# Softmax sums, maxima and side work of 16-wide attention heads, rearranged in an eight-stage fp32 kernel

## The chip, the cores and the metric

The kernel runs on one core of one Trainium2 chip. The metric is the device time of that core in microseconds (us), and the comparison is between the median of several runs of each kernel. TensorE is called PE below, VectorE DVE, ScalarE ACT, GpSimd POOL and SyncE SP.

## What is computed

An input x of 8 batches x 256 tokens x 256 channels passes through four attention blocks, each followed by a feed-forward block (dense, mixture of experts, tree, SwiGLU experts, ternary). All is float32. The change is in the shared attention code, which four of the stages run:

- a1: self attention with a causal mask put on after the softmax, 16 heads, 32 wide
- a2: the same with keys and values from a context of 128 channels, no mask, 16 heads, 32 wide
- b1 and b2: cross attention to the context, 16 heads, 16 wide (b2 with biases)

The reference of one such block, cut to the part that matters:

```python
q = jnp.einsum('bsc,hcd->bhsd', xn, wq)
k = jnp.einsum('btc,hcd->bhtd', yn, wk)
v = jnp.einsum('btc,hcd->bhtd', yn, wv)
a = jax.nn.softmax(jnp.einsum('bhsd,bhtd->bhst', q, k) * D ** (-0.5), axis=-1)
...
o = jnp.einsum('bhst,bhtd->bhsd', a, v)
```

For 16-wide heads D is 16, for the others 32. A fifth attention (one wide head) has code of its own and is not touched.

## The kernel before

**Tiling.** A batch has 256 queries and 256 keys. The 16 heads are taken in 4 groups m = 0 to 3 of four heads. Each head has a band of 32 partitions, so a group fills the 128 partitions; a 16-wide head fills half of its band and leaves 16 partitions (rows of q and k, columns of v) that hold zeros. The matmuls of a group are four small ones side by side in the array, one for each band.

**One group.** Its softmax is worked out twice over. `score` (L720) multiplies q by k with queries on the partitions, for one half i of the 256 queries at a time, into the left half of the PSUM tile `ps_unit`. `tops` (L602, DVE) takes the maximum over the keys, 128x1024 elements. `crown` (L728, PE) turns the maxima of both halves into rows. `lower` (L510, ACT) writes their negative to `minus_top`. `shift` then multiplies k by q with keys on the partitions (L738), into the right half of `ps_unit`, and adds the negative maxima with one more matmul for each head (L742). `exp` (L515, ACT) writes the exponentials to `probs`. `weigh_0` and `weigh_1` multiply them by a matrix of ones (L754, L772: the sums, into `ps_out[:, 1]`) and by v (L763, L776: the values, into `ps_out[:, 0]`). `invert` (L608) takes the reciprocal of the sums on DVE, `divide` (L612) multiplies. `quotient` (ACT), `mend` (POOL) and `send` (PE) split the result in a high and a low part and project it; `store` (L619, and L623 for a bias) adds it to x.

**What sets the order.** The order on each engine is written out by hand: every engine has a `body(b, first, last)` that is looped over the batches, and within it a loop over m. Group m+1 is scored while group m is shifted and exponentiated: score, tops, shift and exp of the two halves take turns on `ps_unit`, since PE doesn't write a bank of it that DVE or ACT still reads. All else of a batch has fixed places in this turn: `project` (q and k of a later group, into `ps_front`) and `make_qk` that copies them out (L496, or L493 with a bias), `project_v` and `make_v`, and for the batch after it the statistics `vary` (L564 to L572), `norm` (L578), the transposes `flip`, the copies `flip_out` on ACT (L469, L484) and `flip_low` on DVE (L588). In a1 `mask` (L381) multiplies probabilities by a triangle, half of them on DVE and half on POOL. On POOL `fetch.cut` splits the weights of the next stage. In b1, `Returns` brings back the rows of the experts: `ask` on POOL issues four indirect DMAs for a batch, and `add` on DVE (L1305) waits for them and adds them to x, as the first thing in `vary`.

Of the kernel before, what the change touches and what calls it, by code (L numbers as in the profile page):

```python
# [140 lines left out]
class Prefetch:  # L141
# [49 lines left out]
    def end(self):  # L191
        self.kit.w_split.end(self.passes)
        for landed in self.kit.w_landed:
# [4 lines left out]
           "ranked put w_high w_low_u w_low_d "  # L198
# [72 lines left out]
STEPS = {"base": 0, "full": 8, "count": 15, "w_lane": 30, "x_lane": 31, "moved": 32, "edge": 40, "back": 48}  # L271


def attention(kit, tag, heads_d, masked, kv, scale, own, pre, affine=None, ctx_affine=None,
# [8 lines left out]
    d = heads_d  # L283
    groups = HEADS // 4
# [6 lines left out]
    with ExitStack() as ctx:  # L291
# [17 lines left out]
        minus_top = work.take("minus_top", [P, S], F32R)  # L309
# [45 lines left out]
        set_up_v.begin(3 if d < 32 else 1)  # L355
# [45 lines left out]
        def _(pool):  # L401
# [61 lines left out]
        def _(act):  # L463
# [23 lines left out]
            def make_qk(b, w):  # L487
# [19 lines left out]
            def lower(b, w):  # L507
                act.wait_ge(crowned.sem, crowned.at(b, w + 1))
# [14 lines left out]
            def body(b, first, last):  # L523
                for m in range(groups):
# [5 lines left out]
                    if m < 2 or m == 3 and not last:  # L530
                        make_qk(b, m + 2)
# [5 lines left out]
                    if m == 2 and not last:  # L537
                        make_qk(b, m + 2)
# [12 lines left out]
        def _(dve):  # L551
            dve.memset(top[:, :, :], 0.0).then_inc(set_up_v.sem, 1)
            if d < 32:
                for h in range(2):
                    dve.memset(v[h][:, :, :, :], 0.0).then_inc(set_up_v.sem, 1)

            def vary(b):
                if returns:
                    returns.add(dve, b)
# [40 lines left out]
            def tops(b, w, i):  # L600
                dve.wait_ge(scored.sem, scored.at(b, 2 * w + i + 1))
                dve.tensor_reduce(top[:, i, :].rearrange("p (j r) -> p j r", r=32)[:, :, 0], ps_unit[:, :, 0:S],  # L602
                                  AX.X, ALU.max).then_inc(maxed.sem, 1)
# [22 lines left out]
            def body(b, first, last):  # L626
                for m in range(groups):
                    if m == 0 and not last:
                        vary(b + 1)
                    if m < 2:  # L630
                        make_v(b, m)
                    if m == 2:
                        if not first:
                            store(b - 1)
# [2953 lines left out]
```

## Time and profile before

| | us |
|---|---|
| median of 3 runs (2828.30 to 2841.01) | 2835.57 |
| the profiled execution | 2835.42 |
| its span, first to last instruction | 2833.6 |
| PE busy (82% of the span) | 2330.6 |
| DVE busy (61%) | 1732.5 |
| ACT busy (39%) | 1095.3 |
| POOL busy (20%) | 571.7 |
| mean granted TensorE clock | 0.926 |

PE's busy share is modelled and says little on its own, as matmuls overlap each other. What decides in a stage is read from the order of events in it: which wait ends last ahead of each step. The four attention stages that run the changed code lie at about 75 to 425 us (a1), 540 to 845 (a2), 1385 to 1740 (b1) and 2005 to 2320 (b2).

### The profile page before, as it was taken

How to read it: one execution, taken by the hardware profiler on the slowest of the kernel's cores; microseconds unless marked ns; L12 is line 12 of the kernel's file. 1: busy time of each engine (PE TensorE's matmuls, PEld its weight loads, DVE VectorE, ACT ScalarE, POOL GpSimd, SP SyncE). 2: the span in 40 equal slices, each digit the busy share in tenths (PEclk: the TensorE clock that was granted, in tenths of full speed). 3: DMA queues.
4: the chain of work that ended last, by engine and by line, in shares of the span. 5: the costliest groups of instructions: out<-in, count | busy, mean ns of one | idle time of the engine just before them, and what ended most of it. 6: DMA issues, size and time to landing. Idle time of an engine off the chain costs nothing. (4 is left out here: it accounts for less than half of the span.)

```text
span 2833.6 us, 53176 instructions
## 1 busy us (share of the span) xinstructions
PE 2330.6 (82%) x20216; PEld 1807.2 (64%) x20224; DVE 1732.5 (61%) x3122; ACT 1095.3 (39%) x1760; POOL 571.7 (20%) x691
## 2 busy tenths in 40 slices
PE   0788889899989978999788888999888888887454
PEld 0656659755558757999755556888655557776332
DVE  6455556556555467877455555776466647765675
ACT  0344335344435344666333333434234331113433
POOL 2233331122211143422123322001022210001100
PEclk9999999899989898999899998999799999998766
DMA  2111110000010124665100000000000000000000
GB/s 80 44 62 67 67 42 16 12 9 8 7 40 9 64 75 143 224 219 208 56 16 30 30 15 11 6 6 8 12 15 14 14 10 3 4 18 29 0 0 30
DMA packets 40462, 121.96 MB, mean 43 GB/s; under 512 B 5801, under 2 KB 20800, under 8 KB 31873
## 3 DMA queue, kind: packets, MB, share of 16 engines
q1 hardware_dynamic: 31728, 76.19, 7.7%
q0 software_dynamic: 8592, 43.85, 4.5%
q8 instruction: 94, 1.54, 0.2%
q14 instruction: 48, 0.39, 0.0%
HBM read 90.91 MB, written 29.10 MB: 42 GB/s over the span
## 5 line engine op out<-in xcount | busy, mean ns | idle before, releaser
L602 DVE TENSOR_REDUCE b_top<-b_ps_unit 128x4 f32<-128x1024 f32 x128 | 156.7, 1224 | 222.4 <-PE b_ps_unit L720 222.4
L602 DVE TENSOR_REDUCE a_top<-a_ps_unit 128x4 f32<-128x1024 f32 x128 | 156.8, 1225 | 191.7 <-PE a_ps_unit L720 191.7
L515 ACT ACTIVATE b_probs<-b_ps_unit 128x1024 f32<-128x1024 f32 x128 | 131.1, 1024 | 367.8 <-PE b_ps_unit L742 367.8
L515 ACT ACTIVATE a_probs<-a_ps_unit 128x1024 f32<-128x1024 f32 x128 | 131.4, 1027 | 312.1 <-PE a_ps_unit L742 312.1
L738 PE MATMUL b_ps_unit<-b_qk 32*128 32x256 f32 x1024 | 94.4, 438 | 63.6 <-DVE b_top L602 46.7
L424 POOL TENSOR_TENSOR b_o_lo<-b_o_one,b_o_hi 128x256 fp32r<-128x256 f32 x64 | 46.7, 729 | 455.6 <-ACT b_o_hi L521 455.6
L738 PE MATMUL a_ps_unit<-a_qk 32*128 32x256 f32 x1024 | 91.9, 428 | 48.7 <-DVE a_top L602 35.0
L608 DVE RECIPROCAL b_o_one<-b_ps_out 128x256 f32<-128x256 f32 x64 | 111.8, 1747 | 11.3 <-PE b_ps_out L776 11.3
L608 DVE RECIPROCAL a_o_one<-a_ps_out 128x256 f32<-128x256 f32 x64 | 111.8, 1747 | 9.1 <-PE a_ps_out L776 7.3
L424 POOL TENSOR_TENSOR a_o_lo<-a_o_one,a_o_hi 128x256 fp32r<-128x256 f32 x64 | 47.8, 746 | 338.6 <-ACT a_o_hi L521 338.6
L129 PE MATMUL experts_ps_h<-experts_x_t_hi,w_hi 128*128 128x256 f32 x368 | 107.8, 293 | 8.9 <-DVE experts_x_t_lo L2037 8.9
L720 PE MATMUL b_ps_unit<-b_qk 32*128 32x256 f32 x1024 | 97.6, 451 | 19.1 <-ACT b_qk L493 7.4
L720 PE MATMUL a_ps_unit<-a_qk 32*128 32x256 f32 x1024 | 92.6, 430 | 20.7 <-ACT a_qk L496 12.9
L738 PEld LDWEIGHTS b_ps_unit<-b_qk 32*128 32x128 f32 x1024 | 41.8, 188 | 104.2 <-DVE b_top L602 73.8
L129 PE MATMUL experts_ps_y<-w_hi,experts_hid_hi 128*128 128x256 f32 x368 | 104.2, 283 | 0.5 <-DVE experts_hid_lo L2056 0.5
L131 PE MATMUL experts_ps_y<-w_hi,experts_hid_lo 128*128 128x256 f32 x368 | 104.2, 283 | 0.0
L130 PE MATMUL experts_ps_y<-w_lo,experts_hid_hi 128*128 128x256 f32 x368 | 104.0, 283 | 0.0
L130 PE MATMUL experts_ps_h<-experts_x_t_lo,w_hi 128*128 128x256 f32 x368 | 103.8, 282 | 0.0
L171 POOL TENSOR_TENSOR w_lo<-raw,w_hi 128x256 fp32r<-128x256 f32 (+8 forms) x112 | 100.6, 898 | 13.0 <-POOL w_hi L169 7.7
L131 PE MATMUL experts_ps_h<-experts_x_t_hi,w_lo 128*128 128x256 f32 x368 | 103.0, 280 | 0.0
L738 PEld LDWEIGHTS a_ps_unit<-a_qk 32*128 32x128 f32 x1024 | 40.9, 183 | 82.0 <-DVE a_top L602 54.6
L138 PE MATMUL a_ps_sent<-all_first 128*128 128x128 f32 x107 | 22.0, 380 | 84.5 <-PEq L877 76.0
(535 smaller groups left out, 7759.4 us busy)
## 6 DMA issues: line engine op xcount, KB each, us to landing
regions<-a_zero SPq DMA_DIRECT2D x16, 1024.0 KB, 5.2
late_w_raw_up<-w_up SPq DMA_DIRECT2D x7, 1028.0 KB, 6.6
late_w_raw_down<-w_down SPq DMA_DIRECT2D x7, 1024.0 KB, 5.0
results<-experts_y_out SPq DMA_DIRECT2D x23, 256.0 KB, 4.1
x<-x SPq DMA_DIRECT2D x2, 2048.0 KB, 9.0
raw<-w_f SPq DMA_DIRECT2D x32, 128.0 KB, 2.3
raw<-w_tree SPq DMA_DIRECT2D x16, 256.0 KB, 2.9
raw<-w_swiglu SPq DMA_DIRECT2D x16, 240.5 KB, 2.7
```

Of the source, the lines that this page charges most:

```text
L129: pe.matmul(out, left[0], right[0], start=start, stop=False)
L130: pe.matmul(out, left[0], right[1], start=False, stop=False)
L131: return pe.matmul(out, left[1], right[0], start=False, stop=stop)
L138: pe.matmul(out, kit.first[:, :], kit.first[:, :], start=True, stop=True)
L171: pool.tensor_tensor(self.kit.w_lo[:, at], raw, self.kit.w_hi[:, at].bitcast(F32), ALU.subtract).then_inc(self.kit.w_split.sem, 1)
L424: pool.tensor_tensor(o_lo[s][:, :], o_one[s][:, :], o_hi[s][:, :].bitcast(F32), ALU.subtract).then_inc(mended.sem, 1)
L515: act.activation(probs[t][:, :, :], ps_unit[:, :, S:2 * S], ACT.Exp, scale=scale).then_inc(exped.sem, 1)
L602: dve.tensor_reduce(top[:, i, :].rearrange("p (j r) -> p j r", r=32)[:, :, 0], ps_unit[:, :, 0:S], AX.X, ALU.max).then_inc(maxed.sem, 1)
L608: dve.reciprocal(o_one[m % 2][:, :], ps_out[:, 1, :]).then_inc(mended_part.sem, 1)
L720: last = pe.matmul(ps_unit[:, j, 0:S], x[r, 0, i * P:(i + 1) * P], x[r, 1, :], start=True, stop=True, tile_position=(32 * j, 0))
L738: pe.matmul(ps_unit[:, j, S:2 * S], x[r, 1, t * P:(t + 1) * P], x[r, 0, :], start=True, stop=False, tile_position=(32 * j, 0))
```

## The change

For 16-wide heads (`spare`, so b1 and b2 alone):

- v is set to 1.0 before its first 16 columns are written, so its 16 unused columns are ones, and the sums come out of the value matmul in the lower 16 partitions of each band of `ps_out[:, 0]`. The matmuls with `ones` are gone. A `stream_shuffle` on DVE moves the sums to all partitions of the band, to `o_one`, and the reciprocal is taken there, after a wait on the shuffle.
- row 16 of a head's q and k is used for the maximum: k has a one there (from a bias), `tops` writes the maxima at column 16, and `lower`, now on DVE, subtracts `ps_crown` from q in place. The matmul with `minus_top` and the `lower` on ACT are gone.

For all four stages:

- `make_qk` in group 2 stands on ACT ahead of the second `exp`, not behind it.
- on DVE `store` and `vary` stand behind `divide`, ahead of `mask`; `norm` ahead of `mask`; `vary` is a group earlier and for batch b+2; `flip_low` is between the two `tops` of group 2.
- in b1 `returns.add` is apart from `vary`, in group 2, and `returns.ask` at the start of POOL's body.
- `fetch.cut` is earlier on POOL, except in a1.

The core of the diff:

```diff
@@ POOL body
                 mask(pool, b, 0, 0)
+                if returns and more and not last:
+                    returns.ask(pool, b + 2)
                 if not first:
                     mend(b, -1)
+                if not masked:
+                    fetch.cut(pool, b)
...
-                if returns and more and not last:
-                    returns.ask(pool, b + 2)
                 mask(pool, b, 3, 0)
                 mend(b, 2)
-                fetch.cut(pool, b)
+                if masked:
+                    fetch.cut(pool, b)
@@ ACT
+                elif spare:
+                    last = act.activation(to[:, :, :].rearrange("p n q -> p (n q)"), ps_front[:, :], ACT.Identity,
+                                          bias=kit.step("unit", 1))
...
             def lower(b, w):
+                if spare:
+                    return
...
                     exp(b, m, 0)
-                    if m < 2 or m == 3 and not last:
+                    if m < 2 or not last:
                         make_qk(b, m + 2)
                     exp(b, m, 1)
...
-                    if m == 2 and not last:
-                        make_qk(b, m + 2)
@@ DVE
-                    dve.memset(v[h][:, :, :, :], 0.0).then_inc(set_up_v.sem, 1)
+                    dve.memset(v[h][:, :, :, :], 1.0).then_inc(set_up_v.sem, 1)
...
+            def lower(b, w):
+
+                if not spare:
+                    return
+                q = qk[w % groups][:, 0, :]
+                dve.wait_ge(crowned.sem, crowned.at(b, w + 1))
+                dve.tensor_tensor(q, q, ps_crown[:, 0:S], ALU.subtract).then_inc(lowered.sem, 1)
 
             def invert(b, m):
                 dve.wait_ge(weighed.sem, weighed.at(b, m + 1))
                 dve.wait_ge(mended.sem, mended.at(b, m - 1))
+                if spare:
+                    kit.apart(dve)
+                    dve.stream_shuffle(o_one[m % 2][:, :], ps_out[:, 0, :], [*range(d, 2 * d), *range(d, 2 * d)]
+                                       ).then_inc(taken_out.sem, 1)
+                    dve.wait_ge(taken_out.sem, taken_out.at(b, m + 1))
+                    dve.reciprocal(o_one[m % 2][:, :], o_one[m % 2][:, :]).then_inc(mended_part.sem, 1)
+                    return
@@ PE
-                    pe.matmul(ps_unit[:, j, S:2 * S], x[r, 1, t * P:(t + 1) * P], x[r, 0, :], start=True, stop=False,
-                              tile_position=(32 * j, 0))
-                for j in range(4):
+                    last = pe.matmul(ps_unit[:, j, S:2 * S], x[r, 1, t * P:(t + 1) * P], x[r, 0, :], start=True,
+                                     stop=spare, tile_position=(32 * j, 0))
+                for j in range(0 if spare else 4):
...
-                for j in range(4):
+                for j in range(0 if spare else 4):
                     pe.matmul(ps_out[32 * j:32 * j + 32, 1, :], ones[:, :], probs[0][:, j, :], start=True, stop=False,
                               tile_position=(0, 32 * j))
```

DVE's new body in full, from the changed kernel:

```python
for m in range(groups):
    if m < 2:
        make_v(b, m)
    more = not (last and m == 3)
    if more:
        tops(b, m + 1, 0)
    if not (first and m == 0):
        invert(b, m - 1)
    if m == 2 and not last:
        flip_low(b + 1)
    if more:
        tops(b, m + 1, 1)
    if not (first and m == 0):
        divide(b, m - 1)
    if m == 0 and not last:
        norm(b + 1)
    if m == 1 and not first:
        store(b - 1)
    if m == 2 and ahead:
        back(b + 2)
    if m == 3 and ahead:
        vary(b + 2)
    mask(dve, b, m, 1)
    if more:
        lower(b, m + 1)
```

PE in b1, around the second shift of group 0, before:

```order
L734 REGISTER_ALU
L738 MATMUL b_ps_unit<-b_qk_12886 128x256 x4
L742 MATMUL b_ps_unit<-b_minus_top,all_first 128x256 x4
L728 MATMUL b_ps_crown<-all_ident,b_top 128x128 x2
L754 MATMUL b_ps_out<-b_probs_12892,b_ones 32x256 x4
L763 MATMUL b_ps_out<-b_probs_12892,b_v_12890 32x256 x4
L720 MATMUL b_ps_unit<-b_qk_12888 128x256 x4
L772 MATMUL b_ps_out<-b_probs_12893,b_ones 32x256 x4
L776 MATMUL b_ps_out<-b_probs_12893,b_v_12890 32x256 x4
L734 REGISTER_ALU
L738 MATMUL b_ps_unit<-b_qk_12887 128x256 x4
L742 MATMUL b_ps_unit<-b_minus_top,all_first 128x256 x4
```

and now:

```order
L772 REGISTER_ALU
L776 MATMUL b_ps_unit<-b_qk_13042 128x256 x4
L766 MATMUL b_ps_crown<-all_ident,b_top 128x128 x2
L801 MATMUL b_ps_out<-b_probs_13048,b_v_13046 32x256 x4
L758 MATMUL b_ps_unit<-b_qk_13044 128x256 x4
L814 MATMUL b_ps_out<-b_probs_13049,b_v_13046 32x256 x4
L772 REGISTER_ALU
L776 MATMUL b_ps_unit<-b_qk_13043 128x256 x4
```

The row with `minus_top` is gone behind each shift, the row with `ones` ahead of each product with v; the wait rows (REGISTER_ALU) stay.

ACT in b1, group 2 of the looped body (`ctx_t` is the context, `qk` the projected q and k), before:

```order
L469 ACTIVATE b_kv_in_hi<-ctx_t 128x256
L484 ACTIVATE b_q_in_hi<-b_ps_front 128x512
L513 REGISTER_ALU
L515 ACTIVATE b_probs_12892<-b_ps_unit 128x1024
L513 REGISTER_ALU
L515 ACTIVATE b_probs_12893<-b_ps_unit 128x1024
L510 ACTIVATE b_minus_top<-b_ps_crown 128x256
L521 ACTIVATE b_o_hi_12895<-b_o_one_12899 128x256
L489 REGISTER_ALU
L496 ACTIVATE b_qk_12886<-b_ps_front 128x512
```

and now:

```order
L477 ACTIVATE b_kv_in_hi<-ctx_t 128x256
L492 ACTIVATE b_q_in_hi<-b_ps_front 128x512
L526 REGISTER_ALU
L527 REGISTER_ALU
L528 ACTIVATE b_probs_13048<-b_ps_unit 128x1024
L497 REGISTER_ALU
L504 ACTIVATE b_qk_13042<-b_ps_front,all_steps 128x512
L526 REGISTER_ALU
L528 ACTIVATE b_probs_13049<-b_ps_unit 128x1024
L534 ACTIVATE b_o_hi_13051<-b_o_one_13055 128x256
```

The copy of q and k for the next batch has moved from behind the second exp, `minus_top` and `o_hi` to between the two exps, and `minus_top` is gone.

DVE in b1, from the second half of group 1 into group 2, before:

```order
L612 TENSOR_TENSOR b_o_one_12898<-b_ps_out,b_o_one_12898 128x256
L616 ISA
L619 ISA
L619 TENSOR_TENSOR x<-b_ps_sent,x 128x512
L586 REGISTER_ALU
L588 TENSOR_TENSOR b_q_in_lo<-b_ps_front,b_q_in_hi 128x512
L601 REGISTER_ALU
L602 TENSOR_REDUCE b_top<-b_ps_unit 128x4
L606 REGISTER_ALU
```

and now:

```order
L648 TENSOR_TENSOR x<-b_ps_sent,x 128x512
L624 REGISTER_ALU
L625 TENSOR_TENSOR b_qk_13044<-b_qk_13044,b_ps_crown 128x256
L615 REGISTER_ALU
L616 TENSOR_REDUCE b_top<-b_ps_unit 128x4
L632 STREAM_SHUFFLE b_o_one_13055<-b_ps_out 128x256
L634 REGISTER_ALU
L635 RECIPROCAL b_o_one_13055<-b_o_one_13055 128x256
L600 REGISTER_ALU
L602 TENSOR_TENSOR b_q_in_lo<-b_ps_front,b_q_in_hi 128x512
L615 REGISTER_ALU
L616 TENSOR_REDUCE b_top<-b_ps_unit 128x4
```

The low part of q's input (`q_in_lo`) stood ahead of both maxima of group 2 and now stands between them, behind the shuffle and the reciprocal; the subtraction of `ps_crown` from `qk` is new.

## Rows read from the trace of the kernel before

**Rows 1.** Six batches of a1, b1, b2: us; PE, PEld, DVE, ACT, POOL busy; clock; DMA.
```profile
126.72:370.75 244.03, 207.34 (x2572) 146.57 (x2572) 143.46 (x180) 104.20 (x180) 80.69 (x90) 0.99 0.15 58
1446.56:1692.45 245.89, 205.73 (x2236) 132.03 (x2235) 140.76 (x174) 84.74 (x144) 72.72 (x89) 0.93 0.08 26
2051.05:2271.87 220.82, 192.84 (x2236) 122.13 (x2234) 134.59 (x187) 87.26 (x156) 45.42 (x60) 0.99 0.05 14
```
**Rows 2.** Timeline of DVE, group 3 of b2: start, us, instruction, idle before and releaser.
```profile
2124.26 1.23 DVE L602 TENSOR_REDUCE b_top<-b_ps_unit 128x4 f32<-128x1024 f32 x1 [3.76 <-PE b_ps_unit L720]
2125.41 1.75 DVE L608 RECIPROCAL b_o_one<-b_ps_out 128x256 f32<-128x256 f32 x1
2128.36 1.23 DVE L602 TENSOR_REDUCE b_top<-b_ps_unit 128x4 f32<-128x1024 f32 x1 [1.20 <-PE b_ps_unit L720]
2129.50 0.41 DVE L612 TENSOR_TENSOR b_o_one<-b_ps_out,b_o_one 128x256 f32<-128x256 f32 x1
...
2133.05 1.23 DVE L602 TENSOR_REDUCE b_top<-b_ps_unit 128x4 f32<-128x1024 f32 x1 [1.35 <-PE b_ps_unit L720]
```
**Rows 3.** Timeline of PE, the same group of b2.
```profile
2125.55 0.71 PE L738 MATMUL b_ps_unit<-b_qk 32*128 32x256 f32 x8 [0.35 <-DVE b_top L602]
...
2127.59 0.71 PE L720 MATMUL b_ps_unit<-b_qk 32*128 32x256 f32 x8
...
2130.14 0.71 PE L738 MATMUL b_ps_unit<-b_qk 32*128 32x256 f32 x8
...
2130.90 0.44 PE L728 MATMUL b_ps_crown<-all_ident,b_top 128*128 128x128 f32 x2
2131.27 0.64 PE L754 MATMUL b_ps_out<-b_probs,b_ones 128*32 128x256 f32 x8
2131.73 0.61 PE L763 MATMUL b_ps_out<-b_probs,b_v 128*32 128x256 f32 x8
2132.27 0.71 PE L720 MATMUL b_ps_unit<-b_qk 32*128 32x256 f32 x8
```
**Rows 4.** Timeline of ACT in b2: the same group, then the end of group 2.
```profile
2126.42 1.02 ACT L515 ACTIVATE b_probs<-b_ps_unit 128x1024 f32<-128x1024 f32 x1 [2.99 <-PE b_ps_unit L742]
...
2157.65 1.02 ACT L515 ACTIVATE b_probs<-b_ps_unit 128x1024 f32<-128x1024 f32 x1 [3.07 <-PE b_ps_unit L742]
...
2159.14 0.84 ACT L493 ACTIVATE b_qk<-b_ps_front,all_cols 128x256 f32<-128x256 f32 x2
```
**Rows 5.** Timeline of PE, then DVE, in b2 where group 1 ends.
```profile
2149.63 0.71 PE L720 MATMUL b_ps_unit<-b_qk 32*128 32x256 f32 x8
2150.28 0.64 PE L772 MATMUL b_ps_out<-b_probs,b_ones 128*32 128x256 f32 x8
...
2150.80 0.69 DVE L588 TENSOR_TENSOR b_q_in_lo<-b_ps_front,b_q_in_hi 128x512 fp32r<-128x512 f32 x1 [1.58 <-ACT b_q_in_hi L484]
2151.41 1.22 DVE L602 TENSOR_REDUCE b_top<-b_ps_unit 128x4 f32<-128x1024 f32 x1
```
**Rows 6.** Timeline of b1 where batch data come back: DVE, then PE.
```profile
1535.47 0.88 DVE L1305 SCALAR_TENSOR_TENSOR x<-late_back,late_back_share,x 128x256 f32 x2 [1.61 <-DMA late_back<-results,late_back_now]
...
1541.05 0.71 PE L738 MATMUL b_ps_unit<-b_qk 32*128 32x256 f32 x8 [3.38 <-DVE b_top L602]
...
1544.01 1.24 PE L720 MATMUL b_ps_unit<-b_qk 32*128 32x256 f32 x8
```
**Rows 7.** Timeline of a1: PE and DVE, group 3; ACT, group 2.
```profile
297.77 0.71 PE L720 MATMUL a_ps_unit<-a_qk 32*128 32x256 f32 x8
...
297.75 0.69 DVE L381 TENSOR_TENSOR a_kept<-a_probs,all_tri 128x512 f32<-128x512 f32 x1 [2.69 <-ACT a_probs L515]
...
299.65 1.23 DVE L602 TENSOR_REDUCE a_top<-a_ps_unit 128x4 f32<-128x1024 f32 x1
...
321.89 1.03 ACT L515 ACTIVATE a_probs<-a_ps_unit 128x1024 f32<-128x1024 f32 x1
```
**Rows 8.** Timeline of PE in a2, first score of group 3.
```profile
722.04 0.71 PE L720 MATMUL a_ps_unit<-a_qk 32*128 32x256 f32 x8 [0.81 <-ACT a_qk L496]
```

More of the change, by code:

```diff
@@ L268, in column @@
         return self.cols[0:rows, at:at + 1]
-STEPS = {"base": 0, "full": 8, "count": 15, "w_lane": 30, "x_lane": 31, "moved": 32, "edge": 40, "back": 48}
+STEPS = {"base": 0, "full": 8, "count": 15, "w_lane": 30, "x_lane": 31, "moved": 32, "edge": 40, "back": 48,
+         "unit": 56}
 def attention(kit, tag, heads_d, masked, kv, scale, own, pre, affine=None, ctx_affine=None,
@@ L283, in attention @@
     d = heads_d
+    spare = d < 32
+    at_top = d if spare else 0
     groups = HEADS // 4
@@ L308, in attention @@
         top = work.take("top", [P, TB, P])
-        minus_top = work.take("minus_top", [P, S], F32R)
+        minus_top = None if spare else work.take("minus_top", [P, S], F32R)
         stats = work.take("stats", [P, TB, 6])
@@ L354, in attention @@
         set_up.begin(1 if blank is None else 2)
-        set_up_v.begin(3 if d < 32 else 1)
+        taken_out = kit.counter("taken_out")
+        set_up_v.begin(3 if spare else 1)
+        taken_out.begin(groups)
         rows_in.begin(len(rows))
@@ L554, in _, with back @@
                 for h in range(2):
-                    dve.memset(v[h][:, :, :, :], 0.0).then_inc(set_up_v.sem, 1)
+                    dve.memset(v[h][:, :, :, :], 1.0).then_inc(set_up_v.sem, 1)
+            def back(b):
+                if returns:
+                    returns.add(dve, b)
             def vary(b):
                 if returns:
-                    returns.add(dve, b)
                     dve.wait_ge(returns.added.sem, returns.added.at(b, TOP * TB))
@@ L624, in store, with body @@
                     last.then_inc(stored.sem, 1)
-            def body(b, first, last):
+            def body(b, first, last, ahead=True):
                 for m in range(groups):
-                    if m == 0 and not last:
-                        vary(b + 1)
                     if m < 2:
                         make_v(b, m)
-                    if m == 2:
-                        if not first:
-                            store(b - 1)
-                        if not last:
-                            flip_low(b + 1)
                     more = not (last and m == 3)
@@ L641, in body @@
                         invert(b, m - 1)
+                    if m == 2 and not last:
+                        flip_low(b + 1)
                     if more:
@@ L645, in body @@
                         divide(b, m - 1)
-                    mask(dve, b, m, 1)
                     if m == 0 and not last:
                         norm(b + 1)
+                    if m == 1 and not first:
+                        store(b - 1)
+                    if m == 2 and ahead:
+                        back(b + 2)
+                    if m == 3 and ahead:
+                        vary(b + 2)
+                    mask(dve, b, m, 1)
+                    if more:
+                        lower(b, m + 1)
             dve.wait_ge(set_up_v.sem, set_up_v.at(0, set_up_v.per))
+            back(0)
             vary(0)
@@ L657, in _ @@
             tops(0, 0, 1)
+            lower(0, 0)
+            back(1)
+            vary(1)
             body(0, True, False)
-            with dve.Fori(1, B - 1) as b:
+            with dve.Fori(1, B - 2) as b:
                 body(b, False, False)
-            body(B - 1, False, True)
+            body(B - 2, False, False, False)
+            body(B - 1, False, True, False)
             invert(B, -1)
@@ L770, in weigh_1 @@
                 vs = v[m // 2 % 2]
-                for j in range(4):
+                for j in range(0 if spare else 4):
                     pe.matmul(ps_out[32 * j:32 * j + 32, 1, :], ones[:, :], probs[1][:, j, :], start=False, stop=False,
@@ L846, in attention @@
         s_.end(1)
+    if spare:
+        taken_out.end(B)
     for s_ in (varied, rooted, normed, flipped, shaped, cut, projected, qk_made, v_cast, v_made, scored, maxed, crowned,
@@ L3564, in layout @@
                  "x_lane": lane + P - B * S // 2, "moved": 2 * P * (E - 1 - e), "edge": B * S * e + 2 * P + 0.5,
-                 "back": (2 * P - B * S) * e - 1}[name]
+                 "back": (2 * P - B * S) * e - 1, "unit": lane % 32 == C // HEADS}[name]
         steps[:, at:at + value.shape[-1]] = value
```

9 lines of the change are left out of this document (5 added, 4 removed).

## The prediction

> **What bounds the kernel now.** I read the stages first. Six batches of a1, b1 and b2 take 40.7, 41.0 and 36.8 us each, and in none of them is an engine busy throughout: in b2 PE is at 87% and DVE at 61% [rows 1]. So the order of events decides, and I followed one group of b2 on three engines [rows 2 to 4]. Score, maximum, shift and exp take turns on `ps_unit`, twice in a group. In the first half the links are: tops start to shift start 1.29 us (2124.26 to 2125.55), shift to exp 0.87 (to 2126.42), exp to next score 1.17 (to 2127.59), score to tops 0.77 (to 2128.36). That is 4.10 us, a closed chain, with PE's own work (project) just fitting into it. In the second half PE is the bound: shift waits until 2130.14 for project_v and send, 1.78 us behind the start of tops where 1.29 would do, and from there shift, crown, ones and values fill 2.13 us until the next score at 2132.27, where the chain alone would need 0.87 + 1.17 = 2.04. The half takes 4.69 us.
>
> Then I looked for halves that are longer. Four kinds of wait stand out in each batch. (1) At the end of group 1 in b2 the score has begun at 2149.63, so tops could start at 2150.40, but DVE is waiting for the copy of q's input and making its low part (L588) and starts at 2151.41: 1.0 us lost [rows 5]. (2) At the end of group 2 the next score needs q and k that ACT copies behind exp, `lower` and `quotient`: ready at 2159.98, where exp alone would allow 2158.82, 1.2 us lost [rows 4]; in a2, with one shorter copy, PE stands 0.81 us [rows 8]. (3) In b1 DVE waits 1.61 us for the experts' rows and then adds them, and PE's shift has waited 3.38 us, where 0.35 is usual [rows 3, 6]. Behind this the score takes 1.24 us instead of 0.71: TensorE is at its level of 1.2 GHz instead of 2.4. The granted clock of b1 is 0.93, of b2 0.99 [rows 1]. (4) In a1 DVE's mask waits for exp until 297.75, and the statistics stand behind it, so tops starts at 299.65 and not 0.78 behind the score, at 298.55: 1.1 us [rows 7].
>
> **The change part by part.**
>
> Ones and minus_top gone (b1, b2). Ones take 0.46 us of PE from start to start (2131.27 to 2131.73), twice a group [rows 3]. The minus_top matmul is cheaper than its row looks: shift and minus_top hold PE 0.76 us (2130.14 to 2130.90) [rows 3], and eight such matmuls without it, a score, hold it 0.65 (2149.63 to 2150.28) [rows 5]. So it gives back 0.11, twice. PE loses 1.14 us of work in a group, but only what lies on the chain counts. First half: exp can start 0.77 behind shift, as tops does behind score, instead of 0.87, and PE has the same 0.1 less: 4.0 us. Second half: behind shift PE needs 0.65 + 0.37 + 0.54 = 1.56, so the chain's 0.77 + 1.17 = 1.94 becomes the bound in place of 2.13: 0.2 less. The ones matmuls themselves then mostly turn into idle time of PE. In a batch: 4 x 0.1 + 4 x 0.2 = 1.2 us in b2, 1.1 in b1 (its halves are a little less bound by PE).
>
> Shuffle and lower on DVE (b1, b2). Neither is in the trace with its operands. `lower` is 128x256 from PSUM and SBUF, as `divide`: 0.41 us [rows 2]. It runs where crown is done, 0.65 + 0.44 us behind shift, and ends some 1.2 us before the next tops: hidden. The shuffle has as bounds 0.41 us, the same size in one pass, and 1.75 us, the reciprocal, the dearest of that size [rows 2]; below nothing it can't be, as it is an added instruction. I take 0.41, as it computes nothing. To it comes a wait on its own result, for which I take 0.15. The first half then holds tops 1.15, shuffle 0.41, wait 0.15, reciprocal 1.67 (by the spacing of starts) = 3.4 of 4.0 us: hidden in three groups of four. Group 2 also holds `flip_low` (0.61) there, 4.0 of 4.0, and `project` waits for this: I take 0.35 us a batch. If the shuffle costs 1.75, the first halves become 4.7 and group 2 loses 1.7: 3 x 0.7 + 1.3 = 3.4 us more a batch, 54 in the 16 batches.
>
> The Trainium skill, page "VectorE: DVE Perf Modes", section "The perf-mode tier table (the rule you actually need)", says that the shuffle has a program for the slowest mode alone and takes about 2400 ns for 2048 elements, where a copy in SBUF takes half. Scaled to 256 elements that is an estimate of 0.3 us by this page, and with it the sum would be some 2 us lower; no run here shows it yet.
>
> flip_low moved (b1, b2): the 1.0 us of (1) goes. What is late next is score to tops, so all of it is gained: 1.0 a batch.
>
> make_qk before the second exp (all four). The copy fits between the exps: project is done before the second shift starts, and exp follows 0.77 to 0.87 us behind that, against 0.60 to 0.84 for the copy. Gained: 1.2 in b2, 0.8 in b1 and a2 (0.81 of idle), about 1.0 in a1, whose row lies between. Seven batches have it.
>
> returns (b1). `add` now comes a batch and a half behind `ask`: the wait is gone. On POOL `ask` holds four DMA issues, some 5.8 us, ahead of a `mend` that is due 8 us later: hidden. `fetch.cut` (4 us) follows that `mend` and is done before the next: hidden. `add` itself, two pairs of 0.88 us or more [rows 6], goes behind `divide` in group 2, where it fills the half: 1.15 + 0.33 + 1.9 + 0.4 for `lower` = 3.8 of 4.0, and I take 0.15 of delay. vary fits into group 3. Gained: 3.38 - 0.35 = 3.0 a batch. Clock: b1 is 4.2 us a batch longer than b2 [rows 1], 3.0 of it is this wait; b2 has about 1 us of copies more; so some 2.2 us are the low clock, and I take them as gained, since no idle time of that length is left.
>
> Side work ahead of the mask (a1). 1.1 us at vary, and about 0.8 at norm, which is shorter by half a microsecond but slowed there. Nothing at store: ACT is the next bound. It makes eight copies for the next batch there and starts the first exp of group 2 at 321.89 with no idle time before it [rows 7]; a tops that comes earlier waits for this.
>
> The sum. b1: 1.1 + 1.0 + 0.8 + 3.0 + 2.2 - 0.35 - 0.15 = 7.6 a batch, six of these, and 4 us for the first and last together, which have no such wait: 50. b2: 1.2 + 1.0 + 1.2 - 0.35 = 3.1, seven of these, and 1: 23. a1: 1.1 + 0.8 + 1.0 = 2.9, 6.5 of these, and 2 for slow stretches that follow its waits: 21. a2: 0.8 x 7 = 6. Together 100 us. The profiled execution took 2835.4 us, as good as the median of 2835.57, so **2736 us**.
>
> **The rivals.**
>
> The clock doesn't follow (0.15). PE's work in b1 and b2 shrinks more than the time. In b2 PE is busy 192.8 of 220.8 us now [rows 1], and would be about 165 of 202, so idle time spreads over every half. If low stretches come in b1 and b2 as now in b1, 2.2 us a batch, b1 gains nothing by the clock and b2 loses: 16 x 2.2 - 4 = 31 back, 2767. For it speaks that low stretches follow waits as short as 1.3 us with others behind them; against it that b2's clock is 0.99 with such waits in each batch. The Trainium skill, page "TensorE: Matmul & The Clock Gate", section "HAM oscillation — how this bites in real kernels", tells of kernels whose TensorE falls to its low clock each time that it waits for data: a rule against this change, which turns work of TensorE into waits.
>
> The shuffle is dear (0.08): 1.75 us, 54 back, 2790.
>
> The side work doesn't hide in a1, since weigh_1 waits for a later mask (0.07): its 12 us are lost, 2748.
>
> More hides than I count (0.08): a shuffle of 0.3 us, no delay in group 2 and no slow stretch anywhere: 13 us more, and the cold first batches gain too: 2715.
>
> Slower than before (0.03). One mechanism: TensorE stays at 1.2 GHz through b1 and b2. A score then takes 1.24 for 0.71 [rows 6]; each half has a score and a shift on its chain, 4 x 0.53 = 2.1 us a group, and project and send in PE's way add about 0.7. That is 2.8 x 64 = 180, less the 100: 2915. It decides from some 36 of the 64 groups on.
>
> The change doesn't do what it says: another wait ends together with the two of (1) and (2), and they stay (0.04): 14 x 2.1 = 29 back, 2765.
>
> **How the numbers follow.** The forecast's case has 0.55 and its own range of 2722 to 2752 (delays of group 2 and of add doubled; first batches). The range of all is 2710 to 2772: it leaves out the dear shuffle and the slower case, 0.11, and some of what lies below 2710 or just above. A difference of 0.5%, 14 us, is about what a measurement of this kernel can tell. Faster by more than that are all cases but the last of the rivals on the clock: 0.96; within it 0.02, if the dear shuffle meets the clock; slower 0.02.
>
> **What would show it.** In b2: halves of 4.0 us everywhere, 4.5 in the second halves of groups 3 and 0; a batch of 33.7. In b1 no wait on DMA at `add`, a batch of about 33.4 and a clock of 0.98 or more. In a1 a batch of 37.8, with exp of group 2 at once behind ACT's copies. In a2 34.1. DVE's `lower` with idle time before it, for crown. PE's idle time before shift at 0.8 us instead of 0.35. Wrong would be the prediction if the shuffle takes over 1.0 us, if `lower` or `add` is what tops waits for, or if the clock in b1 stays at 0.93.

## The result and the profile after

The changed kernel takes 2728.06 us (median of 4 runs, 2725.03 to 2734.24) against 2836.51 for the kernel before: a ratio of 0.9624, 95% interval 0.9596 to 0.9651. Timed again beside the last experiment it takes 2730.01 us, ratio 0.9639, interval 0.9624 to 0.9654. The prediction was 2736. The profiled execution took 2734.24 us with a span of 2732.4, so it is the slowest of the four, and 101.2 us shorter than the one of before.

The time from the first to the last `tops` of each stage, as the trace has it, tells where it went (us):

| | before | after | gained | forecast |
|---|---|---|---|---|
| a1 | 310.4 | 289.7 | 20.7 | 21 |
| a2 | 270.1 | 264.0 | 6.1 | 6 |
| b1 | 312.4 | 258.9 | 53.5 | 50 |
| b2 | 288.2 | 264.2 | 24.0 | 23 |
| between them and ahead of a1 | 1121.0 | 1117.2 | 3.8 | 0 |
| behind b2 | 531.5 | 538.4 | -6.9 | 0 |

Six batches of a1, b1 and b2, as in [rows 1] (us; PE, PEld, DVE, ACT, POOL busy; clock; DMA):

```profile
125.39:351.18 225.79, 207.26 (x2572) 146.75 (x2573) 142.11 (x181) 104.53 (x180) 79.80 (x91) 0.98 0.16 63
1413.64:1610.55 196.91, 166.91 (x1660) 99.14 (x1660) 152.46 (x242) 81.10 (x120) 67.80 (x86) 1.00 0.10 30
1965.13:2164.83 199.70, 166.88 (x1660) 99.43 (x1660) 154.66 (x258) 81.19 (x132) 45.38 (x61) 1.00 0.05 15
```

A batch of b1 takes 32.8 us instead of 41.0, one of b2 33.3 instead of 36.8, one of a1 37.6 instead of 40.7. PE in b2 is busy 166.9 us of 199.7, and was 192.8 of 220.8, yet the granted clock of b1 has gone from 0.93 to 1.00. The row between the stages is no gain that can be told from scatter: in the 12 traces of kernels with the change it lies between 1114.9 and 1121.9 us.

The events of [rows 2] and [rows 3] in the changed kernel, here from group 1 of b2 (the rows of before are from group 3), on DVE and PE:

```profile
2048.74 1.23 DVE L616 TENSOR_REDUCE b_top<-b_ps_unit 128x4 f32<-128x1024 f32 x1 [0.78 <-PE b_ps_unit L758]
...
2050.37 1.75 DVE L635 RECIPROCAL b_o_one<-b_o_one 128x256 f32<-128x256 f32 x1
2052.83 1.23 DVE L616 TENSOR_REDUCE b_top<-b_ps_unit 128x4 f32<-128x1024 f32 x1 [0.70 <-PE b_ps_unit L758]
...
2055.86 0.41 DVE L625 TENSOR_TENSOR b_qk<-b_qk,b_ps_crown 128x256 f32<-128x256 f32 x1
2056.95 1.23 DVE L616 TENSOR_REDUCE b_top<-b_ps_unit 128x4 f32<-128x1024 f32 x1 [0.68 <-PE b_ps_unit L758]
2050.02 0.71 PE L776 MATMUL b_ps_unit<-b_qk 32*128 32x256 f32 x8 [0.77 <-DVE b_top L616]
...
2052.06 0.71 PE L758 MATMUL b_ps_unit<-b_qk 32*128 32x256 f32 x8
```

The two `tops` are 4.09 us apart and the next follows after 4.12, where this group's second half took 5.32. DVE has 0.70 us to spare ahead of the second `tops` and 0.68 ahead of the third. PE waits 0.77 us for `tops` before its shift, where it waited 0.35 [rows 3]: the ones' work has become idle time. Group 3 itself has halves of 4.0 and 4.40 us, which were 4.1 and 4.69.

The shuffle, in all of its 64 uses (duration in ns, least, median and most), with its load of the mask and the reciprocal:

```profile
L632 DVE LOAD_MASK_SELECT b_o_one<-b_ps_out x64: 13/14/15, 1398.6 to 2202.4; - x64
L632 DVE STREAM_SHUFFLE b_o_one<-b_ps_out x64: 436/442/447, 1398.6 to 2202.5; 128x256 f32<-128x256 f32 x64
L635 DVE RECIPROCAL b_o_one<-b_o_one x64: 1752/1753/1755, 1399.1 to 2202.9; 128x256 f32<-128x256 f32 x64
```

It takes 0.44 us, near the lower bound of 0.41, and the reciprocal follows 0.48 us behind its start.

Group 2 of b1, where I had expected delays; DVE, then ACT:

```profile
1507.35 0.63 DVE L602 TENSOR_TENSOR b_q_in_lo<-b_ps_front,b_q_in_hi 128x512 fp32r<-128x512 f32 x1
1508.15 1.23 DVE L616 TENSOR_REDUCE b_top<-b_ps_unit 128x4 f32<-128x1024 f32 x1 [0.17 <-PE b_ps_unit L758]
...
1509.62 0.87 DVE L1345 SCALAR_TENSOR_TENSOR x<-late_back,late_back_share,x 128x256 f32 x2
1510.64 0.88 DVE L1345 SCALAR_TENSOR_TENSOR x<-late_back,late_back_share,x 128x256 f32 x2 [0.15 <-DVE x L1345]
1511.44 0.41 DVE L625 TENSOR_TENSOR b_qk<-b_qk,b_ps_crown 128x256 f32<-128x256 f32 x1
1512.15 1.23 DVE L616 TENSOR_REDUCE b_top<-b_ps_unit 128x4 f32<-128x1024 f32 x1 [0.29 <-PE b_ps_unit L758]
1509.39 0.69 ACT L504 ACTIVATE b_qk<-b_ps_front,all_steps 128x512 f32<-128x512 f32 x1 [2.16 <-PE b_ps_front L131]
1510.21 1.02 ACT L528 ACTIVATE b_probs<-b_ps_unit 128x1024 f32<-128x1024 f32 x1
```

`flip_low` (L602) ends 0.17 us before the second `tops`, `add` (L1345) waits for no DMA, `lower` (L625) ends 0.3 us before the next `tops`, and ACT's copy of q and k (L504) is done 0.1 us before its exp. All four fit, the tightest by a tenth of a microsecond. Both halves take 4.0 to 4.1 us.

### The profile page after: what moved, and what is told of

It reads as the page before. It is cut to its first block and busy times, and to the rows that moved or that the text cites. A ratio compares the mean times of both kernels' runs of the same rounds, so it can differ in the third digit from the quotient of the medians.

```text
span 2732.4 us, 50157 instructions
## 1 busy us (share of the span) xinstructions
PE 2253.7 (82%) x18680; PEld 1740.8 (64%) x18688; DVE 1780.3 (65%) x3314; ACT 1084.2 (40%) x1696; POOL 569.5 (21%) x691
## 5 line engine op out<-in xcount | busy, mean ns | idle before, releaser
L776 PE MATMUL b_ps_unit<-b_qk 32*128 32x256 f32 x1024 | 93.3, 433 | 58.9 <-DVE b_top L616 37.0
L635 DVE RECIPROCAL b_o_one<-b_o_one 128x256 f32<-128x256 f32 x64 | 112.2, 1753 | 2.2
L758 PE MATMUL b_ps_unit<-b_qk 32*128 32x256 f32 x1024 | 93.1, 430 | 23.9 <-ACT b_probs L528 22.6
L131 PE MATMUL experts_ps_y<-w_hi,experts_hid_lo 128*128 128x256 f32 x368 | 104.3, 283 | 0.0
L2301 ACT ACTIVATE tree_sign<-tree_ps_logit 128x1020 f32<-128x1020 f32 x32 | 32.7, 1023 | 139.4 <-PE tree_ps_logit L131 139.4
```

Of the source, the lines that this page charges most:

```text
L131: return pe.matmul(out, left[1], right[0], start=False, stop=stop)
L635: dve.reciprocal(o_one[m % 2][:, :], o_one[m % 2][:, :]).then_inc(mended_part.sem, 1)
L758: last = pe.matmul(ps_unit[:, j, 0:S], x[r, 0, i * P:(i + 1) * P], x[r, 1, :], start=True, stop=True, tile_position=(32 * j, 0))
L776: last = pe.matmul(ps_unit[:, j, S:2 * S], x[r, 1, t * P:(t + 1) * P], x[r, 0, :], start=True, stop=spare, tile_position=(32 * j, 0))
L2301: act.activation(sign[t % 2][:, 2 * r * bank:2 * (r + 1) * bank].rearrange("p (k n) -> p k n", k=2), ps_logit[:, 2 * r:2 * r + 2, 0:bank], ...
```

## The experiments

Each kernel is the changed one with one edit. Stage times are from first to last `tops` and compare with the column "after" above. The comparisons with a ratio are in the table at the end of this section.

**The removed PE work, put back as dead work.** All zeros are added in shift, and the sums go to a part of `ps_out` that nobody reads; the rest of the change stays. The second kernel has the ones alone; minus_top was not put back alone.

```diff
-                for j in range(0 if spare else 4):
+                for j in range(4):
                     r = slice(32 * j, 32 * j + 32)
                     last = pe.matmul(ps_unit[:, j, S:2 * S], kit.first[r, :], minus_top[r, :], start=False, stop=True,
...
-                for j in range(0 if spare else 4):
+                for j in range(4):
                     pe.matmul(ps_out[32 * j:32 * j + 32, 1, :], ones[:, :], probs[0][:, j, :], start=True, stop=False,
```

> In b1 and b2 the matmuls with ones and with minus_top (here all zeros) are back on PE as work that nobody reads; the shuffle, the lower on DVE and every new place stay. My theory, that removed PE work counts only where it lies on the chain of score, tops, shift and exp: first halves go from 4.00 to 4.10 us (exp starts 0.1 later behind shift), second halves by 0.1 to 0.2, in all 64 x 0.25 = 16 us more than the changed kernel, 13 to 20. The rival, that PE's busy time is what counts: 2 x (0.46 + 0.11) us a group, 73 us more.

Measured: b1 268.4 us (+9.5), b2 270.6 (+6.4), together 15.9. A middle batch is 34.08 us in b1 and 34.55 in b2, 1.26 longer than in the changed kernel for both. The first halves are 4.10 to 4.18 us and the second 4.2 to 4.8 again. (In the first batch of b2 the granted clock was 0.90 here and 0.76 in the changed kernel, and it took 33.1 us against 35.3, so b2 shows less than 7 x 1.26.)

> In b1 and b2 only the ones matmuls are back as work that nobody reads; minus_top stays away. My theory: shift to exp stays at 0.77 us, so first halves stay at 4.0; in the second halves PE has 0.65 + 0.37 + 0.46 + 0.54 = 2.02 us behind shift against 1.94 of the chain, 0.1 more in each: 6 us of the 16 that both together cost. The rival, that ones is the larger part as its work is four times that of minus_top: 13 us.

Measured: a batch is 33.2 us in b1 and 33.6 in b2, 0.4 more than in the changed kernel: 14 batches make 5.3 us. First halves are unchanged, second halves 0.07 to 0.15 longer. (Here too the first batch of b2 had a higher clock, 0.85.) So the ones, with most of the removed work, bring the smaller part: 0.4 of 1.26 us a batch. That is near the 6 us expected, and the rival of 13 falls. PE in the kernel with both, in the second half of b2's group 0:

```profile
2048.75 0.71 PE L778 MATMUL b_ps_unit<-b_qk 32*128 32x256 f32 x8
2049.10 0.48 PE L782 MATMUL b_ps_unit<-b_minus_top,all_first 32*128 32x256 f32 x4
...
2049.88 0.64 PE L794 MATMUL b_ps_out<-b_probs,b_ones 128*32 128x256 f32 x8
...
2050.88 0.71 PE L760 MATMUL b_ps_unit<-b_qk 32*128 32x256 f32 x8
```

Shift to score is 2.13 us, the sum of [rows 3]. Without these two it is bound by exp at 1.94. The rival of 73 us falls.

**ACT's copy of q and k, back behind the second exp (all stages).**

```diff
-                    if m < 2 or not last:
+                    if m < 2 or m == 3 and not last:
                         make_qk(b, m + 2)
...
+                    if m == 2 and not last:
+                        make_qk(b, m + 2)
```

> Only make_qk of group 2 is back behind the second exp and quotient on ACT. My theory: the first score of the next group waits for it, 1.0 us a batch in a1, 0.85 in a2, 0.8 in b1 and 1.2 in b2, seven batches each: 27 us more than the changed kernel, seen as second halves of group 2 of 5.3 / 5.1 / 4.9 / 5.2 us. The rival, that the gap is then filled by another wait that this place had only hidden: under 10 us.

Measured: a1 296.7 (+7.0), a2 270.6 (+6.6), b1 265.9 (+7.0), b2 270.9 (+6.7), together 27.3; in b1 1.4 of the 7.0 are one slow stretch (some microseconds at TensorE's level of 1.2 GHz). The second halves of group 2 are 5.29, 5.08, 4.80 and 4.95 us, which were 4.31, 4.19, 4.00 and 4.00. PE in b1, where group 2 ends:

```profile
1458.61 0.64 PE L803 MATMUL b_ps_out<-b_probs,b_v 128*32 128x256 f32 x8
1460.34 0.71 PE L760 MATMUL b_ps_unit<-b_qk 32*128 32x256 f32 x8 [1.09 <-ACT b_qk L504]
```

It idles 1.09 us until the copy is there, where the changed kernel's score waits 0.3 for exp.

**flip_low, back ahead of both tops (b1, b2).**

```diff
                     if m < 2:
                         make_v(b, m)
+                    if m == 2 and not last:
+                        flip_low(b + 1)
...
-                    if m == 2 and not last:
-                        flip_low(b + 1)
```

> Only flip_low is back at the start of DVE's group 2, ahead of both tops. My theory: each batch of b1 and b2 loses the 1.0 us that DVE waited there before, less what ACT's lower took ahead of the copy (0.3): 0.7 x 14 = 10 us more than the changed kernel, 8 to 14. The rival, that the new place costs as much as it gains since shuffle, reciprocal and flip_low fill the first half: 0 to 3 us.

Measured: b1 274.5 (+15.6), b2 270.9 (+6.7), together 22. The wait itself is as expected: the second half of group 1 is 4.83 instead of 4.00 us in b1 and 4.94 instead of 4.13 in b2, 14 x 0.82 = 11.5. But in b1 a slow stretch comes in group 2 of five of the six middle batches. DVE, then PE in one of them:

```profile
1480.99 0.69 DVE L602 TENSOR_TENSOR b_q_in_lo<-b_ps_front,b_q_in_hi 128x512 fp32r<-128x512 f32 x1 [1.39 <-ACT b_q_in_hi L492]
1481.60 1.22 DVE L616 TENSOR_REDUCE b_top<-b_ps_unit 128x4 f32<-128x1024 f32 x1
1482.88 0.71 PE L776 MATMUL b_ps_unit<-b_qk 32*128 32x256 f32 x8 [1.58 <-DVE b_top L616]
...
1484.90 1.23 PE L758 MATMUL b_ps_unit<-b_qk 32*128 32x256 f32 x8 [0.41 <-ACT b_probs L528]
```

PE waits 1.58 us for `tops`, and 2 us later its score takes 1.23 instead of 0.71 us. The same two of PE in b2, with the same waits ahead of them, stay at the high clock:

```profile
2048.29 0.71 PE L776 MATMUL b_ps_unit<-b_qk 32*128 32x256 f32 x8 [1.57 <-DVE b_top L616]
...
2050.32 0.71 PE L758 MATMUL b_ps_unit<-b_qk 32*128 32x256 f32 x8 [0.41 <-ACT b_probs L528]
```

Over six batches of b1:

```profile
1419.97:1630.99 211.02, 177.77 (x1660) 106.81 (x1660) 153.03 (x242) 80.97 (x120) 67.72 (x86) 0.94 0.09 28
```

The clock is 0.94 instead of 1.00. The expectation held for the wait and missed this: in b1 a batch is 2.35 us longer, 0.8 of it the wait and 1.5 the clock; in a middle batch of b2, with the same wait at the same place, it is 0.8 longer and no more. So with the rest of the change in place this move is worth 2.35 us a batch in b1, and not the 1.0 of my term.

**ask, add and vary of b1, back at their old places.**

```diff
                 mend(b, 1)
+                if returns and more and not last:
+                    returns.ask(pool, b + 2)
...
+                    if returns and m == 0 and not last:
+                        back(b + 1)
+                        vary(b + 1)
                     if m < 2:
                         make_v(b, m)
```

> In b1 alone ask, add and vary are back at their old places (ask in POOL's group 2, add and vary at the start of DVE's group 0, for batch b+1). My theory: DVE waits for the DMAs again, 3 us in the second half of group 3, and PE falls to its low clock behind it, 1.4 to 3.5 us more in group 0: 4.5 to 5 us a batch, six batches, 27 to 32 us more than the changed kernel, with b1's granted clock at 0.93. The rival, that the low clock comes from other causes than this wait: 18 us and a clock that stays near 1.0.

Measured: b1 289.4 us, 30.5 more, all other stages the same but for slow stretches in a1. The second half of group 3 takes 7.3 to 7.7 us six times, 4.2 to 4.3 in the changed kernel: 20.3 us. The first half of group 0 takes 5.3 to 6.0 instead of 4.0: 9.8 us. DVE, then PE:

```profile
1458.56 0.42 DVE L625 TENSOR_TENSOR b_qk<-b_qk,b_ps_crown 128x256 f32<-128x256 f32 x1 [1.17 <-PE b_ps_crown L770]
1459.76 1.28 DVE L1349 SCALAR_TENSOR_TENSOR x<-late_back,late_back_share,x 128x256 f32 x2 [0.78 <-DMA late_back<-results,late_back_now]
1461.19 0.88 DVE L1349 SCALAR_TENSOR_TENSOR x<-late_back,late_back_share,x 128x256 f32 x2 [0.15 <-DVE x L1349]
1464.80 1.24 PE L780 MATMUL b_ps_unit<-b_qk 32*128 32x256 f32 x8 [4.21 <-DVE b_top L616]
```

The six batches of b1, columns as above:

```profile
1413.74:1639.40 225.66, 176.44 (x1660) 106.25 (x1660) 157.78 (x246) 81.07 (x120) 72.00 (x91) 0.93 0.09 28
```

DVE waits for crown, then 0.78 us for the DMAs, then adds, and PE has waited 4.21 us when its shift runs at the low clock. Two thirds of the price are the wait and the work in its wake, one third is the clock, which is 0.93 as it was before the change. The total is within the 27 to 32 us expected, and the rival of 18 us with a clock near 1.0 falls.

**store in a1, back behind the mask.**

```diff
-                    if m == 1 and not first:
+                    if m == 1 and not first and not masked:
                         store(b - 1)
...
                     mask(dve, b, m, 1)
+                    if m == 1 and not first and masked:
+                        store(b - 1)
```

> In a1 alone store is back behind DVE's mask in group 1, so that tops of group 2 starts 1.1 us later. My theory, that ACT's eight copies for the next batch hold the first exp of group 2 anyway: the second half of group 1 grows from 4.1 to 5.2 us, the first half of group 2 shrinks from 5.14 to 4.1, and a1 stays within 1 us of the changed kernel's 289.7 us from first to last tops. The rival, that tops is what holds that half: 7 x 1.1 = 8 us more.

Measured: a1 289.7 us, the same. Group 1's second half is 5.21 us instead of 4.10 and group 2's first half 4.09 instead of 5.14. DVE, then ACT:

```profile
226.37 0.68 DVE L648 TENSOR_TENSOR xo<-a_ps_sent,x 128x512 f32 x1
227.09 0.76 DVE L652 TENSOR_TENSOR xo<-xo,a_a_li_b 128x256 f32 x2
227.76 1.22 DVE L616 TENSOR_REDUCE a_top<-a_ps_unit 128x4 f32<-128x1024 f32 x1
229.34 0.61 ACT L490 ACTIVATE a_q_in_hi<-a_ps_front,all_cols 128x256 fp32r<-128x256 f32 x1
229.91 1.02 ACT L528 ACTIVATE a_probs<-a_ps_unit 128x1024 f32<-128x1024 f32 x1
```

`tops` starts only at 227.76, behind `store`, and the exp of group 2 at 229.91, at once behind ACT's last copy. In the changed kernel (DVE, then ACT, an earlier batch) `tops` stands a microsecond further ahead of the exp, and the exp again comes at once behind the last copy:

```profile
153.17 1.23 DVE L616 TENSOR_REDUCE a_top<-a_ps_unit 128x4 f32<-128x1024 f32 x1 [0.19 <-PE a_ps_unit L758]
155.87 0.61 ACT L490 ACTIVATE a_q_in_hi<-a_ps_front,all_cols 128x256 fp32r<-128x256 f32 x1
156.32 1.07 ACT L528 ACTIVATE a_probs<-a_ps_unit 128x1024 f32<-128x1024 f32 x1
```

In a batch that makes these copies the move is worth 0.07 us, as good as nothing, as forecast. In the last batch, which makes none, it is worth 1.1; this trace has one slow stretch in a1 and the changed kernel's has two, 1.5 us each, which hides it in the stage's time.

**vary and norm in a1, back behind the mask.**

```diff
                     mask(dve, b, m, 1)
+                    if m == 0 and not last and masked:
+                        norm(b + 1)
+                    if m == 3 and ahead and masked:
+                        vary(b + 2)
```

> In a1 alone vary and norm are back behind DVE's mask. My theory: tops waits for them, 1.1 us in six batches and 0.8 in seven, 12 us more than the changed kernel in a1. The rival, that a mask which follows them would have held PE's weigh_1 so that nothing was gained: 0 to 4 us.

Measured: a1 302.4 us, 12.8 more. DVE where group 3 ends:

```profile
293.85 0.69 DVE L386 TENSOR_TENSOR a_kept<-a_probs,all_tri 128x512 f32<-128x512 f32 x1 [2.68 <-ACT a_probs L528]
294.45 0.74 DVE L578 BATCH_NORM_STATS2 a_stats<-x 128x6 f32 x2
...
296.02 1.23 DVE L616 TENSOR_REDUCE a_top<-a_ps_unit 128x4 f32<-128x1024 f32 x1 [0.21 <-issue]
```

The statistics stand between the mask and `tops` again, and the half is 6.42 instead of 5.04 us; with norm it is 5.99 instead of 5.20. The rival of 0 to 4 us falls.

**The shuffle three times (b1, b2).**

```diff
-                    dve.stream_shuffle(o_one[m % 2][:, :], ps_out[:, 0, :], [*range(d, 2 * d), *range(d, 2 * d)]
-                                       ).then_inc(taken_out.sem, 1)
-                    dve.wait_ge(taken_out.sem, taken_out.at(b, m + 1))
+                    for k in range(3):
+                        kit.apart(dve)
+                        dve.stream_shuffle(o_one[m % 2][:, :], ps_out[:, 0, :], [*range(d, 2 * d), *range(d, 2 * d)]
+                                           ).then_inc(taken_out.sem, 1)
+                        dve.wait_ge(taken_out.sem, taken_out.at(b, 3 * m + k + 1))
```

> In b1 and b2 the shuffle is done three times, each waited for, which costs DVE 2 x 0.48 us more in each first half. My theory, that the changed kernel's first half has about 0.65 us to spare on DVE in groups 3, 0 and 1 and 0.17 in group 2 (its idle time before the second tops): 0.3 us more in 47 halves and 0.8 in 14, 25 us more. The rival, that later waits take it up since the second half has slack of its own: under 10 us. The other rival, that DVE is the bound throughout: 0.96 x 61 = 59 us.

Measured: b1 274.6 (+15.7), b2 281.1 (+16.9), together 32.6, of which some 6 are slow stretches. The edit costs 1.26 us of DVE a group, not 0.96, since each shuffle waits 0.15 for the one before. In b1 the first halves are 4.56 instead of 4.0 or 4.1, and 5.09 in group 2. But the second halves of groups 3 and 0 shrink from 4.24 and 4.39 to 3.86 and 3.94: there PE was behind, and a later `tops` only lets it catch up. So the room on DVE is as I had worked out, and the first rival is right in two groups of four. That the 26 us without slow stretches lie at the 25 expected is luck: the edit cost more than I took, and the second halves gave some of it back. The dear shuffle of the forecast, at 1.75 us, would have had about this price, and not 54 us.

**send ahead of project_v on PE (all stages).** What is left in the changed kernel is a wait of PE in groups 3 and 0. PE in b2:

```profile
2035.00 0.71 PE L758 MATMUL b_ps_unit<-b_qk 32*128 32x256 f32 x8
2035.95 0.33 PE L129 MATMUL b_ps_front<-w_hi,b_kv_in_hi 128*128 128x128 f32 x1 [0.24 <-ACT b_qk L501]
...
2037.53 0.71 PE L776 MATMUL b_ps_unit<-b_qk 32*128 32x256 f32 x8
```

The value projection waits 0.24 us for the copy of q and k, with `send` ready to go behind it, and shift starts late.

```diff
+                    if m == 3 or not first and m != 2:
+                        send(b, m - 2)
                     if m == 0:
                         project_v(b, 1)
                     if m == 3 and not last:
                         project_v(b + 1, 0)
-                    if m == 3 or not first and m != 2:
-                        send(b, m - 2)
```

> A try to go below the changed kernel: on PE send stands ahead of project_v in all four stages, so that PE works while ACT still copies q and k, for which project_v waits. My theory: the second halves of groups 3 and 0 lose this wait, 0.3 us in b2, 0.1 to 0.2 in b1, nothing in a1 and a2, where project_v doesn't wait: 14 x 0.45 = 5 to 7 us less than the changed kernel. The rival, that PE's work and not the wait fills that half, or that v comes too late for DVE and ACT: 0, or more time.

> The changed kernel again, beside the next one on the same chip: 0.962 of the time before, 0.959 to 0.966.

> The kernel with send ahead of project_v again. In its first trace the four stages were 16 us shorter than in the changed kernel's, 3 of them a slow stretch in a1 that need not come each time. So 10 to 16 us less than the changed kernel, a ratio to the kernel before of 0.957 to 0.959. The rival: what the stages gain is lost between them, 0 to 4 us less.

Measured, in the two traces: a1 284.6 and 288.9, a2 262.0 and 262.1, b1 255.5 and 257.2, b2 258.5 and 258.5. The second halves of groups 3 and 0 are 4.03 and 4.11 us in both b stages, from 4.24 and 4.39 in b1 and 4.40 and 4.57 in b2. It gains in a2 and a1 too, 0.1 to 0.2 us a half, which I had not expected: there the projection stands behind the score without a wait that the trace calls one. So the 5 to 7 us of the first expectation were too few. Timed side by side, it takes 2719.49 us against 2730.01 of the changed kernel, 10.5 us or 0.4% less, and the intervals don't overlap. This is at the lower edge of the 10 to 16 us expected, and the ratio of 0.9596 just outside 0.957 to 0.959. The first timing, 0.9627, was not taken beside the changed kernel and doesn't tell the two apart. It is the fastest version here.

| kernel | us, median | before, median | ratio | 95% interval |
|---|---|---|---|---|
| changed | 2728.06 | 2836.51 | 0.9624 | 0.9596 to 0.9651 |
| changed, again | 2730.01 | 2832.65 | 0.9639 | 0.9624 to 0.9654 |
| dead work on PE | 2744.39 | 2827.88 | 0.9695 | 0.9664 to 0.9726 |
| copy of q and k behind | 2757.59 | 2827.88 | 0.9741 | 0.9709 to 0.9773 |
| flip_low ahead | 2750.79 | 2827.88 | 0.9713 | 0.9681 to 0.9744 |
| returns at old places | 2763.08 | 2827.88 | 0.9760 | 0.9728 to 0.9792 |
| send first | 2720.89 | 2826.53 | 0.9627 | 0.9606 to 0.9648 |
| send first, again | 2719.49 | 2832.65 | 0.9596 | 0.9583 to 0.9610 |

The kernels without a ratio ran once each: store behind 2729.11 us, vary and norm behind 2737.35, three shuffles 2760.02, dead ones 2735.45.

## Why the prediction was right, and where it was not

**The bound.** Right. Chains of waits set the time and busy shares don't: dead work that holds PE for over 1 us a group costs 0.3 us a group.

**Ones and minus_top, 1.1 to 1.2 us a batch.** Right: 1.26 by putting them back. The ones alone bring 0.4, so the other 0.9 are minus_top's, the smaller instruction. It lies between shift and exp: the first halves are longer by 0.1 us only where it is back.

**Shuffle and lower hidden.** Right, and better than forecast. The delay of 0.35 us a batch in group 2 didn't come: I had left 4.0 us of DVE work for 4.0 us, it is 3.9 of 4.09. That is a mis-sized term, which the sum holds thirteen times: 13 x 0.35 = 4.6 us. The 0.44 us of the shuffle are near the lower bound, and the estimate of 0.3 us scaled from the Trainium skill (page "VectorE: DVE Perf Modes", section "The perf-mode tier table (the rule you actually need)") is too small: here the measurement decides. It was scaled by the number of elements alone, and no pass of DVE here goes by that: an addition over 128x512 takes 0.69 us and a product over 128x256 0.41 (L648 and L641).

**flip_low, 1.0 a batch.** The wait was right (0.82 with ACT's `lower` gone), its price in b1 was not: 2.35 us a batch, since the clock falls behind it. I had tied the low clock to the DMA wait alone. The sum didn't suffer, since the edits overlap: put back one at a time, ones, copy, `flip_low` and returns cost b1 9.5 + 7.0 + 15.6 + 30.5 = 62.6 us, and all of them together had gained 53.5. That the DMA wait and `flip_low` share slow stretches would explain it. For it speaks that the kernel before, which has both waits, has a slow stretch in group 2 in two of six middle batches of b1, where the kernel with `flip_low` alone put back has five; no run put just these two back.

**make_qk.** Right in mechanism in all four stages, and in size but for b2: 27.3 us by putting it back, where 1.0 + 0.8 + 0.8 + 1.2, seven times, is 26.6. The halves grow by 0.98, 0.88, 0.80 and 0.95 us, so b2's term of 1.2 was too large for this move alone, and the slow stretch in b1 filled the total up. That half of b2 did gain 1.32 us by the whole change. 0.2 of it is the work of ones and minus_top, and close to 0.2 goes with no edit that was put back, as it does with `flip_low` in b2. ACT's `lower`, which stood ahead of both copies, would explain it; no run has it back.

**Returns, 3.0 a batch, and the clock, 2.2.** Right in mechanism and in total: 30.5 us by putting them back, 31 forecast. Both terms were a little off: the wait and the work in its wake took 3.4 us a batch, the clock 1.6. The 0.15 for `add` didn't come.

**a1.** Right for the batch: 12.8 us for vary and norm (forecast 12), next to nothing for `store`, ACT the next bound. A batch without a slow stretch takes 37.1 us, which was 40.05: 2.95 gained for 2.9 forecast. The term of 2 us for slow stretches was wrong: the trace of before has two of them, the changed kernel's two as well, 1.5 us each. That the stage still comes to 20.7 for 21 is luck, as `store` brings 1.1 us in the last batch.

**The rival on the clock.** The forecast gave 0.15 to it. It did not come: PE is idle more evenly and stays at its high clock through the six middle batches of b1 and of b2. Short waits (0.77 us in the first halves, 0.3 in most of the second) leave the clock at 1.00, behind one of 1.58 us the clock fell in five of six batches of b1, behind one of 1.57 in none of b2, and one of 4.21 us did so each time. The Trainium skill (page "TensorE: Matmul & The Clock Gate", section "HAM oscillation — how this bites in real kernels") tells of a kernel that falls to its low clock at each wait for data. As a rule against this change it did not hold, since the waits that came are the short ones; the trace agrees with it for the wait of 4.21 us.

**The sum.** The stages gained 104.3 us where 100 were forecast; the delays of `flip_low` and `add` that didn't come are 5.5 us, 13 x 0.35 + 6 x 0.15. The profiled execution had 3.8 us less between the stages and 6.9 more behind b2, in code that the change doesn't touch. The medians differ by 108.5 and, timed again, by 102.6. Not tried alone were the new place of `fetch.cut` and those of `store`, `vary` and `norm` in a2, b1 and b2.

## What to carry to other kernels

Follow one period of the loop on all engines and write down which link each wait ends on; work that is removed counts only on that chain, and the smallest instruction on it can be worth more than the largest beside it. Move side work to where the engine waits anyway, ahead of the instruction that waits, and ask which engine is next: in a1 one of three such moves was worth nothing, since ACT was ready no earlier. When a wait of one to four microseconds goes from a loop that keeps TensorE busy, count its slow stretches too: here they were a third of the price of one wait and nearly two thirds of that of another.

## What the runs showed that I had not expected

The stages behind b2 run the same code in all kernels, and take between 529.2 and 538.4 us in 13 traces. The changed kernel, from the last `tops` of b2 to the end (us; PE, PEld, DVE, ACT, POOL busy; clock; DMA):

```profile
2194.03:2732.40 538.37, 363.19 (x2049) 292.80 (x2057) 348.63 (x819) 152.19 (x229) 40.83 (x58) 0.81 0.03 11
```

The same of the one with three shuffles:

```profile
2228.45:2757.70 529.25, 357.00 (x2057) 285.39 (x2057) 349.77 (x828) 152.13 (x229) 39.70 (x58) 0.83 0.03 12
```

The longer one has a granted clock of 0.81, the shorter 0.83. No edit goes with it, and the changed kernel's second trace has 535.1 us. Nine microseconds of such scatter are a third of one percent, more than `store` or the ones alone bring, and middle batches of a stage told these apart where total times could not. The first batch of b2 scatters in the same way: it takes 35.33 us at a granted clock of 0.76 in the changed kernel, and 30.08 at 1.00 in the one with vary and norm of a1 put back, which has the same code there. Why was not tried.

A wait of 0.8 us more, at the same place in b1 and in b2, brought slow stretches in five of six batches of b1 and in none of the six of b2. PE's waits there are the same, 1.58 and 1.57 us. What differs in that group is little: b2 adds its biases, and b1 the experts' rows, which in the batch shown come only after the fall. What makes one fall and the other not is left open.
